# A causal transformer block on one core: shared banks for narrow scores, long TensorE items in parts, a fourth exp buffer

### Which function is being tuned?

```python
def _L0_ffn_ref(x, w1, b1, w2, b2):
    h = jax.nn.gelu(jnp.einsum('bse,eh->bsh', x, w1) + b1, approximate=False)   # 256 -> 1024
    return jnp.einsum('bsh,he->bse', h, w2) + b2
...
kqv = x @ W_attn + b_attn                       # q, k, v by head
att = jnp.einsum('bhqd,bhkd->bhqk', q, k) * scale
att = jnp.where(causal[None, None], att, -jnp.inf)
att = jax.nn.softmax(att, axis=-1)
y = jnp.einsum('bhqk,bhkd->bhqd', att, v)       # heads are joined after it
return y @ W_proj + b_proj
...
x = x + 0.5 * _L0_ffn_ref(_layernorm(x), w1, b1, w2, b2)
x = x + _L0_attn_ref(_layernorm(x), W_attn, b_attn, W_proj, b_proj)
x = x + 0.5 * _L0_ffn_ref(_layernorm(x), w1, b1, w2, b2)
```

### Which lines change?

Where two pairs' scores fit one pair of banks (width 256 or 128, at the diagonal), one item holds both: their matmuls write side by side, and one exp, one mask and one maximum serve both. U, QK, V and O become two items each and D four, which the planner may part with other items; U still runs on end. The exp buffers go from 3 to 4, and the split gelus `gh` and `gl` from a place for each of a half's four items to a ring of 3. In the table of costs the cast's cost goes from 0.51 to 0.70.

```diff
-PSLOTS = 3
+PSLOTS = 4
 QSLOTS = 3
 GSLOTS = 4
+HSLOTS = 3
+BOTH = 2
+PARTS_OF = dict(U=2, D=4, QK=2, V=2, O=2)
...
+def maxes_of(s):
+
+    at = [(i, c) for i in range(TPB) for c in range(step_of(s)[2] + 1)]
+    return [(s, p, i, c) for i, c in at for p in ((BOTH,) if 2 * max_width(s, i, c) <= BLK else range(PAIRS))]
+
+
+def pairs_at(s, kt):
+    return (BOTH,) if 2 * score_width(s, kt) <= BLK else range(PAIRS)
+
+
+M_OF = [maxes_of(s) for s in range(NS)]
 MAXES = [m for ms in M_OF for m in ms]
-SCORES = [(s, kt, p) for s in range(NS) for kt in range(kts_of(s)) for p in range(PAIRS)]
+SCORES = [(s, kt, p) for s in range(NS) for kt in range(kts_of(s)) for p in pairs_at(s, kt)]
...
+def in_parts(kind, items):
+    return [(*x, q) for x in items for q in range(PARTS_OF[kind])]
+
+
+def first(kind, x):
+
+    return kind, (*x, 0) if kind in PARTS_OF else x
+
+
+def last(kind, x):
+    return (*x, PARTS_OF[kind] - 1) if kind in PARTS_OF else x
...
-    "PE": dict(T=NORMS, U=UPS, D=UPS, V=PARTS, QK=STEPS, M=MAXES, MT=STEPS, S=SCORES, PV=VALUES, YT=STEPS, YC=PARTS,
-               O=PARTS),
+    "PE": dict(T=NORMS, U=in_parts("U", UPS), D=in_parts("D", UPS), V=in_parts("V", PARTS), QK=in_parts("QK", STEPS),
+               M=MAXES, MT=STEPS, S=SCORES, PV=VALUES, YT=STEPS, YC=PARTS, O=in_parts("O", PARTS)),
...
-                if HALF_NO[x[:3]]:
-                    yield "PE", "D", (*HALVES[HALF_NO[x[:3]] - 1], x[3])
+                if UP_NO[x] >= HSLOTS:
+                    yield "PE", "D", last("D", UPS[UP_NO[x] - HSLOTS])
...
-                    need = BANKS_OF.get(kind, 1 if kind == "D" and x[3] == 0 else 0)
+                    need = BANKS_OF.get(kind, 0) if kind not in PARTS_OF or x[-1] == 0 else 0
+                    need = 0 if kind == "D" and x[3] else need
...
-        gh, gl = sb("gh", [P, FT, HB], F32R), sb("gl", [P, FT, HB], F32R)
+        gh, gl = sb("gh", [P, HSLOTS, 2, HB], F32R), sb("gl", [P, HSLOTS, 2, HB], F32R)
...
+                    if x_[2] == BOTH:
+                        w = score_width(*x_[:2])
+                        tri = pw[:, i % PSLOTS, :, 0:2 * w].rearrange("p u (q w) -> p u q w", q=2)[:, :, :, 0:P]
+                        heads = [[0, 2], [0, 2]]
...
+                    if p == BOTH:
+                        row = part[:, s % 2, i:16:4, c].rearrange("p (u q) -> p u q", q=2)
+                        scores = two(kind, x_)[:, :, 0:2 * w].rearrange("p u (q w) -> p u q w", q=2)
...
-                    if i >= FT // 2:
-                        dve.wait_ge(s_down, i - FT // 2 + 1)
-                    nc.vector.tensor_copy(gh[:, js, :], gel[:, i % GSLOTS, :, :]).then_inc(s_gh, 1)
+                    if i >= HSLOTS:
+                        dve.wait_ge(s_down, i - HSLOTS + 1)
...
+                    f, n, hb, pp, q = x_
+                    e, t = q // 2, q % 2
+                    g, j = UP_NO[x_[:4]] % HSLOTS, 2 * pp + e
+                    if q == 0:
+                        pe.wait_ge(s_gl, UP_NO[x_[:4]] + 1)
+                        if pp == 0 and HALF_NO[f, n, hb]:
+                            pe.wait_ge(s_res, HALF_NO[f, n, hb])
+                    toks = slice(t * P, (t + 1) * P)
+                    done = product(one(kind, (f, n, hb, 0))[:, t * C:(t + 1) * C], gh[:, g, e, toks], gl[:, g, e, toks],
+                                   w2h[:, j, :], w2l[:, j, :], j == 0 and t == 0, j == FT - 1 and t == 1)
+                    if q == 3:
+                        done.then_inc(s_down, 1)
...
+                    for a, q in enumerate(range(PAIRS) if p == BOTH else (p,)):
+                        for u in range(2):
+                            rows = slice(KR * u, KR * (u + 1))
+                            done = nc.tensor.matmul(pair[:, u, a * w:(a + 1) * w],
+                                                    qring[rows, s % QSLOTS, q, i * P:(i + 1) * P],
+                                                    kbuf[rows, PAIRS * g + q, c * BLK:c * BLK + w],
+                                                    start=True, stop=c < qb)
...
-                        i = S_NO[s, kt, h // 2]
-                        last = nc.tensor.matmul(pvb[32 * h:32 * h + VW, BLK - w:BLK], vall[:, kt, HG * g + h, :],
-                                                pw[:, i % PSLOTS, h % 2, 0:w],
+                        i = S_NO[s, kt, BOTH if both else h // 2]
+                        a = h // 2 * w if both else 0
+                        done = nc.tensor.matmul(pvb[32 * h:32 * h + VW, BLK - w:BLK], vall[:, kt, HG * g + h, :],
+                                                pw[:, i % PSLOTS, h % 2, a:a + w],
```

More of the change, by code:

```diff
@@ L74 @@
 UPS = [(*h, pp) for h in HALVES for pp in range(FT // 2)]
-M_OF = [[(s, p, i, c) for i in range(TPB) for p in range(PAIRS) for c in range(step_of(s)[2] + 1)] for s in range(NS)]
+def maxes_of(s):
[4 more added lines that the diff above has]
+M_OF = [maxes_of(s) for s in range(NS)]
 MAXES = [m for ms in M_OF for m in ms]
-SCORES = [(s, kt, p) for s in range(NS) for kt in range(kts_of(s)) for p in range(PAIRS)]
+SCORES = [(s, kt, p) for s in range(NS) for kt in range(kts_of(s)) for p in pairs_at(s, kt)]
 VALUES = [(s, kt) for s in range(NS) for kt in range(kts_of(s))]
@@ L91 @@
 M_AT = {m: (i, len(ms)) for ms in M_OF for i, m in enumerate(ms)}
-LAST_S = [S_NO[s, kts_of(s) - 1, PAIRS - 1] for s in range(NS)]
+LAST_S = [S_NO[s, kts_of(s) - 1, BOTH] for s in range(NS)]
 LAST_PV = [PV_NO[s, kts_of(s) - 1] for s in range(NS)]
+def in_parts(kind, items):
[4 more added lines that the diff above has]
+    return (*x, PARTS_OF[kind] - 1) if kind in PARTS_OF else x
 WORK = {
-    "PE": dict(T=NORMS, U=UPS, D=UPS, V=PARTS, QK=STEPS, M=MAXES, MT=STEPS, S=SCORES, PV=VALUES, YT=STEPS, YC=PARTS,
-               O=PARTS),
+    "PE": dict(T=NORMS, U=in_parts("U", UPS), D=in_parts("D", UPS), V=in_parts("V", PARTS), QK=in_parts("QK", STEPS),
+               M=MAXES, MT=STEPS, S=SCORES, PV=VALUES, YT=STEPS, YC=PARTS, O=in_parts("O", PARTS)),
     "ACT": dict(T=NORMS, QK=STEPS, MT=STEPS, YC=PARTS, YS=STEPS, U=UPS, S=SCORES),
@@ L104 @@
 COST = {
-    "PE": dict(T=0.45, U=1.45, D=1.45, V=1.42, QK=1.4, MT=0.12, YT=0.45, YC=0.45, O=1.42),
+    "PE": dict(T=0.45, U=0.725, D=0.3625, V=0.71, QK=0.7, MT=0.12, YT=0.45, YC=0.45, O=0.71),
     "ACT": dict(T=0.64, QK=0.73, MT=0.31, YC=0.64, YS=0.64, U=0.99),
-    "DVE": dict(LN=1.39, T=0.73, C=0.51, R=0.73, V=0.73, QK=0.79, N=0.29, MT=0.32, YT=0.84, YC=0.73, O=1.27),
+    "DVE": dict(LN=1.39, T=0.73, C=0.70, R=0.73, V=0.73, QK=0.79, N=0.29, MT=0.32, YT=0.84, YC=0.73, O=1.27),
     "POOL": dict(LN=1.09, X=1.27, B=1.32, C=1.37, S=0.45),
@@ L111 @@
 AFTER = {"PE": 0.31, "ACT": 0.12, "DVE": 0.12, "POOL": 0.15, "SP": 2.2}
-BANKS_OF = dict(T=1, U=1, V=1, QK=1, MT=1, YT=1, YC=1, O=2, M=2, S=2)
+BANKS_OF = dict(T=1, U=1, D=1, V=1, QK=1, MT=1, YT=1, YC=1, O=2, M=2, S=2)
 SWITCH, TABLE = 0.095, 1.28
@@ L160, in due_at @@
         if kind == "S":
-            return due[x[0]] + (due[x[0] + 1] - due[x[0]]) * (x[1] + x[2] / 2) / kts_of(x[0])
+            return due[x[0]] + (due[x[0] + 1] - due[x[0]]) * (x[1] + x[2] % 2 / 2) / kts_of(x[0])
         if kind == "PV":
@@ L175, in cost @@
         if kind == "S":
-            return score_width(*x[:2]) * 0.000427 + 0.02 if engine == "PE" else score_width(*x[:2]) * 0.001667 + 0.21
+            w = score_width(*x[:2]) * (2 if x[2] == BOTH else 1)
+            return w * 0.000427 + 0.02 if engine == "PE" else w * 0.001667 + 0.21
         if kind == "M":
-            w = max_width(x[0], *x[2:])
-            masked = 0.15 if x[3] == step_of(x[0])[2] else 0.0
+            both = 2 if x[1] == BOTH else 1
+            w = max_width(x[0], *x[2:]) * both
+            masked = 0.15 * both if x[3] == step_of(x[0])[2] else 0.0
             return w * 0.000427 + 0.02 + masked if engine == "PE" else w * 0.00208 + 0.195
@@ L188, in awaited @@
                 if x[0] != 1 and HALF_NO[x[0] // 2, x[1], x[2]]:
-                    yield "PE", "U", (*HALVES[HALF_NO[x[0] // 2, x[1], x[2]] - 1], 3)
+                    yield "PE", "U", (*HALVES[HALF_NO[x[0] // 2, x[1], x[2]] - 1], 3, 1)
                 if x[0] == 1 and x[1]:
-                    yield "PE", "QK", (NG * x[1] - 1,)
-                    yield "PE", "V", (x[1] - 1, 1)
+                    yield "PE", "QK", last("QK", (NG * x[1] - 1,))
+                    yield "PE", "V", last("V", (x[1] - 1, 1))
+            elif kind in PARTS_OF and x[-1]:
+                yield "PE", kind, (*x[:-1], x[-1] - 1)
             elif kind == "U":
@@ L195, in awaited @@
             elif kind == "D":
-                yield "POOL", "C", x
+                yield "POOL", "C", x[:4]
                 if x[3] == 0 and HALF_NO[x[:3]]:
@@ L199, in awaited @@
             elif kind == "V":
-                yield "DVE", "T", (1, *x)
+                yield "DVE", "T", (1, *x[:2])
                 if x[0] and x[0] % NB == 0:
@@ L212, in awaited @@
             elif kind == "PV":
-                for p in range(PAIRS):
```

(141 more changed lines are left out.)

8 lines of the change are left out of this document (4 added, 4 removed).

### What does the profiler show before the change?

The page is one execution under the profiler, slowest core; times in us unless marked ns, Lnnn a source line. Parts: engine busy times, 40 slices in busy tenths (PEclk is TensorE's granted clock), DMA queues, the critical chain, the costliest instruction groups (busy, mean ns, idle before and its releaser), DMA issues.

```text
span 2996.5 us, 53527 instructions
## 1 busy us (share of the span) xinstructions
PE 2657.7 (89%) x20416; PEld 1616.9 (54%) x20416; DVE 1892.2 (63%) x2540; ACT 1636.3 (55%) x2232; POOL 1000.5 (33%) x1265
## 2 busy tenths in 40 slices
PE   4999998888999998988899999988889999998886
PEld 4656555544576655544466565554446665554344
DVE  5566766775366676776446667676635767667641
ACT  1345555555645556556654556556565455655564
POOL 6424332231354324133144524232216442332013
PEclk9889999999999999999999999999999999999998
DMA  2211101000111011000011111010101111001000
GB/s 69 45 34 23 37 12 23 26 12 12 37 27 44 17 33 23 19 19 12 12 48 31 29 23 30 20 26 12 23 14 35 48 23 37 12 12 30 12 8 8
DMA packets 57092, 76.19 MB, mean 25 GB/s; under 512 B 11664, under 2 KB 31760, under 8 KB 56848
## 3 DMA queue, kind: packets, MB, share of 16 engines
q1 hardware_dynamic: 56848, 72.78, 10.1%
HBM read 11.93 MB, written 8.39 MB: 7 GB/s over the span
## 4 chain that ended last, share of the span: by engine, by line
PE 76%; ACT 9%; DVE 8%; issue 4%; POOL 1%; DMA 0%; SPq 0%; ACTq 0%; POOLq 0%; DVEq 0%
PE ring L809 33%; PE pvb L936 17%; PE ring L920 11%; PE ring L898 10%; ACT pw L793 7%; DVE part L717 6%; PE ring L805 3%; PE ring L905 2%; ACT gel L785 1%; ACT L793 1%; POOL xn L600 1%; DVE gh L683 1%; DVE xs L691 0%; DMA b2b<-in_L_ffn_b 0%; DVE dnl L708 0%
## 5 line engine op out<-in xcount | busy, mean ns | idle before, releaser
L717 DVE TENSOR_REDUCE part<-ring 128x2 f32<-128x1024 f32 (+3 forms) x1280 | 1331.7, 1062 | 578.4 <-PE ring L905 302.0
L793 ACT ACTIVATE pw<-ring 128x1024 f32<-128x1024 f32 (+3 forms) x1280 | 1120.7, 896 | 875.4 <-PE ring L920 784.9
L620 POOL TENSOR_SCALAR_AFFINE_SELECT pw<-pw 128x256 f32<-128x256 f32 x512 | 208.1, 410 | 1514.1 <-ACT pw L793 1511.9
L920 PE MATMUL ring<-qring,kbuf 64*128 64x512 f32 (+3 forms) x2560 | 560.5, 436 | 130.4 <-ACT pw L793 69.1
L898 PE MATMUL ring<-kbuf,qring 64*128 64x512 f32 (+3 forms) x2560 | 566.6, 438 | 115.7 <-ACT pw L793 62.7
L936 PE MATMUL pvb<-pw,vall 128*17 128x512 f32 (+3 forms) x5120 | 610.3, 549 | 23.1 <-ACT pw L793 18.4
L898 PEld LDWEIGHTS ring<-kbuf,qring 64*128 64x128 f32 x2560 | 259.3, 190 | 458.1 <-issue 155.0
L920 PEld LDWEIGHTS ring<-qring,kbuf 64*128 64x128 f32 x2560 | 251.2, 187 | 445.7 <-ACT pw L793 184.9
L614 POOL TENSOR_TENSOR gl<-gel,gh 128x512 fp32r<-128x512 f32 x256 | 336.9, 1327 | 138.0 <-DVE gh L683 138.0
L809 PE MATMUL ring<-w2h,gh 128*128 128x256 f32 x1024 | 313.3, 306 | 1.1 <-issue 0.6
L809 PE MATMUL ring<-xfh,w1h 128*128 128x256 f32 x1024 | 296.0, 289 | 7.6 <-DVE xfl L675 5.9
(11 more groups left out here) (86 smaller groups left out, 2547.9 us busy)
## 6 DMA issues: line engine op xcount, KB each, us to landing
kbuf<-dnh SPq DMA_DIRECT2D x128, 128.0 KB
qring<-dnh SPq DMA_DIRECT2D x128, 128.0 KB
xs<-in_L_attn_x SPq DMA_DIRECT2D x16, 512.0 KB, 3.9
kbuf<-dnl SPq DMA_DIRECT2D x64, 128.0 KB
qring<-dnl SPq DMA_DIRECT2D x64, 128.0 KB
out<-xs SPq DMA_DIRECT2D x16, 512.0 KB, 2.9
vall<-in_L_ffn_w SPq DMA_DIRECT2D x2, 1024.0 KB, 6.6
qring<-mhl SPq DMA_DIRECT2D x128, 8.0 KB
```

Of the source, the lines that this page charges most:

```text
L620: nc.gpsimd.affine_select(out=tri, in_=tri, compare_op=ALU.is_ge, fill=0.0, base=0, pattern=[[0, 2], [1, P]], channel_multiplier=-1).then_ ...
L717: nc.vector.tensor_reduce(row, two(kind, x_)[:, :, 0:w], axis=AX.X, op=ALU.max).then_inc(s_max, 1)
L793: nc.scalar.activation(pw[:, i % PSLOTS, :, 0:w], two(kind, x_)[:, :, 0:w], ACT.Exp, scale=SCALE).then_inc(s_exp, 1)
L920: last = nc.tensor.matmul(pair[:, u, 0:w], kbuf[rows, PAIRS * g + p, kt * P:(kt + 1) * P], qring[rows, s % QSLOTS, p, BLK - w:BLK], start= ...
```

### How fast was the old version?

| quantity | before |
|---|---|
| time, median of 3 runs | 2992.91 us (2992.37 to 3002.71) |
| profiled execution: time, span | 2998.2 us, 2996.5 us |
| TensorE (PE) busy | 2657.7 us, 89% |
| VectorE (DVE) busy | 1892.2 us, 63% |
| ScalarE (ACT) busy | 1636.3 us, 55% |
| GpSimd (POOL) busy | 1000.5 us, 33% |
| mean granted TensorE clock | 0.967 of full speed |
| exp, 128 x 1024 elements (896 of them) | 1024 ns each |
| exp, 128 x 256 elements (128 of them) | 382 ns each |
| maximum, 128 x 512 and 128 x 256 elements (128 of each) | 688 ns and 421 ns each |

### What happened to the run time?

New time over old: 1.0106, so slower.

The changed kernel takes 3030.34 us (median of 6 runs, 3025.2 to 3038.07) against 3002.51 us of the kernel before (6 runs, the three of the table before among them): ratio 1.0106, 95% interval 1.0086 to 1.0127. It is slower by 1.1%, where 2932 us, about 2% faster, was forecast.

The account below looks back on a forecast made before the run. The prediction took TensorE, busy for 89% of the span, as the bound. From 2993 us it took 115 us of bank waits and added 54 us for interruptions: about 2932 us, range 2865 to 2990.

Parts of the forecast that it names:

- some 300 interruptions among the 1,152 new seams: Long TensorE items: estimated count of seams used, each adding two changes of layout; +54 us in all.
- The price of an interruption: TensorE at a broken-off long item: two changes of layout, 0.09 us more each, 0.18 us together.
- The gain: TensorE's waits for a pair of banks (exps, maxima): half of 230 us was to go, -115 us.
- letting scores in sooner: Long items in parts: scores enter as banks come free, not after 12 matmuls (1.4 us); within the -115 us.
- The fourth exp buffer: Holds both pairs of a key tile during the next two; one width's exps stood 20.3 us; within -115 us.
- The shared banks: Two narrow scores in one pair of banks: about 21 us of ScalarE, as much of VectorE; within -115 us.
- The strongest way to the other side: Nearly every seam used (180 us), waits falling only 115 us: about 3058 us; slower by over 0.5% got 0.13.

### Why was the prediction wrong?

**The main cause.** The long TensorE items (the feed-forward products and the projections) are now in 2 or 4 parts, with 1,152 seams between parts. The kernel became slower because the planner breaks these items off at nearly every seam, and each change of TensorE's layout that comes of it (rows in halves, columns in quarters, whole array) costs about 0.18 us. With all of the change in place but no item broken off, the kernel took 2863.5 us; with the items broken off at 960 of 1,152 seams it took 3030.3 us. These 167 us are more than the 141 us that the rest of the change gains over the kernel before (3004.9 us beside those runs).

**The step that failed** was the estimate "some 300 interruptions among the 1,152 new seams", +54 us; 960 seams are interrupted, at a cost of 167 us. It was a guess at how a due-time order would use the seams, and the planner's rules decide it in one line of the change, `yield "PE", kind, (*x[:-1], x[-1] - 1)`: a later part waits for the end of the part before it, and an end on TensorE is counted with 0.31 us added. When TensorE comes free the next part of its own item is therefore never ready, and anything else that is ready goes first, whether it is due or not. Even the up products, which were to run on end, are interrupted at 246 of 256 seams. With that one line out, and the items still in parts, 211 seams are interrupted and the kernel took 2873.6 us. The 300 was a fair guess of what due times alone would do.

**The price of an interruption held, by errors that cancel.** Forecast: two changes of layout at 0.09 us, 0.18 us. Measured: 0.174 us of time (166.8 us for 960 interruptions) and 0.200 us of TensorE busy time. But 960 interruptions add only 980 changes, about one each. At 176 of the seams only other products or transposes of the whole array stand, which change no layout, and the scores and value products that went into the others left changes out elsewhere. A change costs 0.196 us (192.1 us for 980), twice what was read; some 17 of the 192.1 us go with a lower granted clock (mean 0.973 against 0.979), an estimate from the busy time per matmul at its two levels, and without them it is about 0.18 us. The forecast saw the 0.21 us before the first matmul of the new layout and missed the 0.22 us behind it, where matmuls in line are 0.12 us apart. The same lies in the records of the changed kernel as a longer first matmul (0.39 against 0.28 us) and, in the stretches read, in no idle time. The planner's own cost of 0.095 us for a switch has the same fault. The Trainium skill, "TensorEngine Tiling (Array Packing)", section Tiling Modes, Key Properties, says that changing the tiling mode drains TensorE. The traces agree that a change costs time on both sides (0.21 and 0.22 us where 0.12 us is the step in line); the price is from them.

**The gain held by luck, with its parts out of proportion.** Forecast was -115 us, half of 230 us of waits for banks. Without interruptions the kernel is 141 us faster than before, of which recorded bank waits are only 49 us (230.4 to 181.3 us) and TensorE's busy time 72 us (2657.7 to 2585.9 us) in the profiled runs. Of the 72 us some 31 go with the granted clock, which is 0.967 before and 0.979 here, by the same estimate; what raised it is open. The forecast also had the parts themselves shorten the waits, by letting scores in sooner: the interruptions took 34 us off the bank waits (181.3 to 147.2 us) and added the 192 us of busy time. The fourth exp buffer is worth 0.9% of the kernel before (2889.9 against 2863.5 us): taking it away brought ScalarE's waits for value products back to 53.0 us, and cost 26 us of time. The shared banks, counted as 21 us of ScalarE and as much of VectorE, are worth 2.4% (2934.1 against 2863.5 us): TensorE's waits for exps are 75.3 us with them and 116.3 us without. Some 44 us of the gain (141 - 26 - 71) are left over when these two are taken from it; whether it is the ring of 3, the cast's cost, the order of maxima, the clock or the two acting together wasn't tried.

**The strongest way to the other side was named** as nearly every seam being used, 180 us, with the gain staying at 115 us: 3058 us. That is what happened, with 167 and 141 us in these places. It deserved more than a chance of 13%: the rule that forces it stood in the change.

**What was not the cause.** The parts as such, the ring of 3 and the new order of maxima stand in the kernel of 2873.6 us too. The clock was not lower in the changed kernel than before, but higher (0.970 to 0.974 in its runs, 0.960 to 0.967 in those of the kernel before). And the parts under the same rule, put on the kernel before without the rest of the change, made it 5.9% slower (3174.7 us), though with the maxima in an order of their own.

### What carries over to other kernels?

When a greedy planner gets finer items, look at what makes the next piece of the same item ready: a latency meant for other engines, charged from an engine to itself, turned nearly every seam into an interruption here. Count the changes of mode in the two planned orders before believing a saving in waits; here 928 more changes (2,214 to 3,142) at 0.18 us are 167 us, more than the 115 us that the waits were to give. Read the price of a change from both sides of the seam, the step into it and the step behind it, since it may stand in the profile as busy time, as here.

### What was not expected of the hardware?

A change between the row, column and whole-array layouts costs 0.187 to 0.196 us of TensorE time in the two comparisons where the number of changes was moved by about a thousand (187.8 us for 1,006, 192.1 us for 980), and about 0.17 to 0.18 us without what goes with the granted clock, an estimate. In the stretches read none of it shows as idle. Busy time is thus no measure of work: the same 20,416 matmuls were busy for 2585.9 us in the fastest of these kernels and for 2845.5 us in the slowest, and of the difference about 50 us go with the clock (mean 0.979 and 0.960).
